# GpSimd's product with C in a selective scan: its wait for the next product with B taken out

**Trace summary.** The page is one execution under the profiler, slowest core; times in us unless marked ns, Lnnn a source line. Parts: engine busy times, 40 slices in busy tenths (PEclk is TensorE's granted clock), DMA queues, the critical chain, the costliest instruction groups (busy, mean ns, idle before and its releaser), DMA issues.

```text
span 4839.1 us, 51451 instructions; the slowest of 8 cores (4817.2 to 4839.1 us)
## 1 busy us (share of the span) xinstructions
PE 2914.4 (60%) x11792; PEld 1061.5 (22%) x11792; DVE 3541.4 (73%) x3108; ACT 2535.4 (52%) x3844; POOL 2194.7 (45%) x1062
## 2 busy tenths in 40 slices
PE   2447265473365474665574755766757667667779
PEld 0113021121021121221231212322313223222334
DVE  1122588988888888989789888888889888888111
ACT  3154467766667667665545565545445354453322
POOL 0000355555545455556456555555556555555000
PEclk8768587695587596786796967987979879889889
DMA  9834544345435343235243332342543423323454
GB/s 141 145 109 128 166 135 128 116 149 143 130 124 181 121 154 106 81 95 181 72 136 133 114 117 81 116 150 70 166 134 103 150 74 120 133 79 102 152 174 144
DMA packets 228201, 611.29 MB, mean 126 GB/s; under 512 B 22688, under 2 KB 105088, under 8 KB 217024
## 3 DMA queue, kind: packets, MB, share of 16 engines
q1 hardware_dynamic: 223104, 579.39, 38.0%
q0 software_dynamic: 4800, 28.61, 4.5%
HBM read 510.44 MB, written 140.77 MB: 135 GB/s over the span
## 4 chain that ended last, share of the span: by engine, by line
issue 29%; DVE 28%; PE 20%; ACT 10%; DMA 6%; POOL 3%; DVEq 2%; SPq 1%; another core or an unknown queue 1%; ACTq 0%; POOLq 0%
DVE r_h L1028 15%; DVE r_bt L995 8%; PE ps_w L1210 5%; POOL r_tmp L1292 3%; PE ps_w L1196 3%; PE ps_w L1170 3%; PE ps_w L1110 2%; PE ps_y L1238 2%; PE ps_w L1104 2%; DMA r_w<-wout_bf 2%; DMA r_w<-wmod 1%; ACT b_s L633 1%; ACT ps_dA L750 1%; ACT b_s L658 1%
## 5 line engine op out<-in xcount | busy, mean ns | idle before, releaser
L1292 POOL TENSOR_TENSOR r_tmp<-r_h,b_C 128x1024 bf16<-128x1024 f32 x1024 | 2175.9, 2125 | 2199.6 <-DVE r_bt L995 2196.1
L1028 DVE TENSOR_TENSOR_SCAN r_h<-ps_dA,st_h,r_bt 128x1024 f32<-128x1024 f32 x1024 | 2402.8, 2347 | 7.6 <-ACT st_h L764 7.4
L750 ACT ACTIVATE ps_dA<-r_g,c_A 128x1024 f32<-128x1024 bf16 x1024 | 1145.7, 1119 | 1474.4 <-DVE r_h L1028 1462.5
L1238 PE MATMUL ps_y<-r_tmp,c_eye 128*128 128x512 bf16 x2048 | 779.9, 471 | 1390.4 <-POOL r_tmp L1292 1199.9
L995 DVE TENSOR_TENSOR r_bt<-r_g,b_B 128x1024 bf16<-128x1024 bf16 x1024 | 702.2, 686 | 13.5 <-DMA b_B<-bc_hbm 13.3
L1238 PEld LDWEIGHTS ps_y<-r_tmp,c_eye 128*128 128x128 bf16 x2048 | 152.3, 101 | 1908.9 <-issue 1880.4
L1196 PE MATMUL ps_w<-b_t,r_w 128*128 128x512 bf16 x2048 | 488.6, 391 | 33.6 <-ACT b_t L704 33.6
L1210 PE MATMUL ps_w<-b_u,r_w 128*128 128x512 bf16 x2048 | 491.6, 393 | 0.0
L1104 PE MATMUL ps_w<-b_u,r_w 128*128 128x512 bf16 x1024 | 263.5, 404 | 133.9 <-DVE b_s L876 79.8
L876 DVE SCALAR_TENSOR_TENSOR b_s<-b_s,ps_w 128x512 bf16<-128x512 f32 x128 | 87.1, 680 | 298.0 <-ACT b_s L633 236.7
L1196 PEld LDWEIGHTS ps_w<-b_t,r_w 128*128 128x128 bf16 x2048 | 204.6, 100 | 293.9 <-issue 66.6
(11 more groups left out here) (123 smaller groups left out, 2549.9 us busy)
## 6 DMA issues: line engine op xcount, KB each, us to landing
r_w<-win_bf SPq DMA_DIRECT2D x128, 640.0 KB, 4.9
r_w<-w2q_bf SPq DMA_DIRECT2D x144, 512.0 KB, 4.0
r_g<-g_hbm SPq DMA_DIRECT2D x64, 1024.0 KB, 6.3
r_w<-w1q_bf SPq DMA_DIRECT2D x128, 512.0 KB, 3.5
g_hbm<-b_u SPq DMA_DIRECT2D x128, 256.0 KB, 2.4
r_w<-wout_bf SPq DMA_DIRECT2D x64, 512.0 KB, 4.1
b_u<-xs SPq DMA_DIRECT2D x32, 512.0 KB, 8.8
g_hbm<-b_s SPq DMA_DIRECT2D x128, 128.0 KB, 4.0
```

The source lines that it names most:

```text
L750: act.activation(ps_dA[u % 2][:], r_g[j % 2][:, 0:SS], AF.Exp, scale=c_A[:, g * NS + n:g * NS + n + 1]).then_inc(s_dA, 1)
L1028: dve.tensor_tensor_scan(r_h[u % 3][:], ps_dA[u % 2][:], r_bt[u % 3][:], st_h[:, col:col + 1], op0=OP.mult, op1=OP.add).then_inc(s_scan, 1)
L1238: mm = pe.matmul(ps_y[:, hh * 512:(hh + 1) * 512], c_eye[:], r_tmp[v % 4][:, hh * 512:(hh + 1) * 512], start=(n == 0), stop=False)
L1292: pool.tensor_tensor(r_tmp[v % 4][:], r_h[v % 3][:], b_C16[:, n * SS:(n + 1) * SS], OP.mult).then_inc(s_tmp, 1)
```

**Starting point.**

- time, median of 2 runs: 4850.66 us (4841.12 to 4860.2)
- time of the profiled execution: 4840.6 us
- span of the profiled execution: 4839.1 us
- VectorE busy: 3541.4 us (73%)
- TensorE busy, weight loads aside: 2914.4 us (60%)
- ScalarE busy: 2535.4 us (52%)
- GpSimd busy: 2194.7 us (45%)
- VectorE busy from 430 to 4,300 us (most of the scan): 3262.6 us of 3,870 us
- GpSimd idle before the product with C: 2199.6 us

**Reference program.**

```python
def step(h, inp):
    u_t, dt_t, B_t, C_t = inp
    dA = jnp.exp(dt_t[:, :, None] * A)
    h = dA * h + (dt_t * u_t)[:, :, None] * B_t[:, None, :]
    y = jnp.einsum('bdn,bn->bd', h, C_t)
    return (h, y)
...
y = y * jax.nn.silu(res)
return y @ W_out + b_out + x
```

**Change tried.** One wait is taken out of GpSimd's loop. The product with C of unit v waits only for its own scan, besides the waits for its output buffer and for C.

```diff
@@ pool_program
                 if v >= 4:
                     pool.wait_ge(s_ymm, v - 3)
                 pool.wait_ge(s_scan, v + 1)
-
-                pool.wait_ge(s_bt, min(u + 2, NU))
                 pool.tensor_tensor(r_tmp[v % 4][:], r_h[v % 3][:], b_C16[:, n * SS:(n + 1) * SS], OP.mult
                                    ).then_inc(s_tmp, 1)
```

**Predicted.** VectorE was taken to set the pace in the scans; 740 us of blocking, less 200 us absorbed by idle time and 60 us gained on TensorE, gave +480 us: 5,330 us, range 5,090 to 5,600 us.

**After the run.** The edit cost 10.4% of the run time.

The kernel after takes 5371.43 us (median of 2 runs, 5346.72 to 5396.15) against 4850.66 us before: a ratio of 1.1041, 95% interval 1.0955 to 1.1126. The ratios in this document compare fast runs, those in which the cores of neither die show a clearly lower granted clock and a longer time, and they differ somewhat from the quotient of two medians (here 1.1074).

A forecast was written before the change was run, and what follows sets the result against it.

The forecast's parts named there:

- What bounds, and the cause: Scan stretch: VectorE sets the pace, 3,262.6 of 3,870 us busy; GpSimd's product with C, moved forward, meets the product with B.
- Who comes first: After each scan: a product with B following at once should win; behind a background step, GpSimd gets in first.
- The price of a unit that pays: Between scans with a background step: about 1.2 us becomes nearly 2.9 us, costing 1.6 us a unit.
- How many units pay: Scans with a background step behind them: about 36 of 79 in three stretches, so some 460 of 1,024; 740 us.
- The deductions: Off the 740 us: 200 us of VectorE's idle time absorbing the wait, 60 us from TensorE getting its product earlier.
- Sum: Whole kernel: blocking of 740 us less the deductions gives +480 us, so 5,330 us.
- The other side: VectorE's idle time swallows all blocking and the earlier product with C shortens the background chain: about 4,800 us.
- That GpSimd would win the race also where no step lies between: Units where the product with B follows the scan at once: if GpSimd starts first there too, time passes 6,000 us.

**Why the prediction was right in its time, and where its sum was off.**

**What bounds, and the cause: right.** The prediction let VectorE set the pace, and expected GpSimd's product with C, moved to the end of its own scan, to meet VectorE's product with B and hold it up. That is what happened: the main cause of the loss is that GpSimd's product with C, once it no longer waited, could start in front of VectorE's product with B where a background step came between the scan and that product, and held it up, or held the step itself. The mean of the product with B went from 686 to 1,126 ns. With the wait put back only in the 633 of 1,023 units with such a step the kernel took 4853.61 us, against 4853.29 us for the kernel before on the same chip; with it put back in the other 390 alone, 5390.31 us. With GpSimd's product replaced by two fills that start as early but read nothing, it took 4861.39 us, and no product with B was over 694 ns.

**Who comes first: right where no step lies between.** The prediction said that a product with B straight behind its scan would win. In the 390 units of this kind on core 1 the interval from scan to scan is 2.869 us, of 2.871 before, and GpSimd takes 2.41 us in the mean for 2.12. The Trainium skill has this as a rule (SBUF — State Buffer, "Who interferes with whom"): a VectorE instruction with two SBUF inputs contends with a GpSimd instruction that reads SBUF, not with one that only writes it, and the one that starts first keeps the shared ports until it ends. The kernel with the fills agrees, and so do the two orders after the change: with the product with B in front GpSimd takes 2.42 us, with GpSimd in front the product with B takes 2.32 us for 0.69.

**The price of a unit that pays: right.** 1.6 us was taken: the time between two scans was to go from 1.2 to nearly 2.9 us, with GpSimd's 2.12 us in it. After the change such a unit took 5.08 us, of 3.44 before: +1.64 us. Held products with B were 1.71 us longer in the mean, and all units that paid grew by 1.54 us in the mean.

**How many units pay: wrong.** The prediction counted 36 of 79 scans in three stretches of the timeline and made 460 units with a step of it; there are 633. And it let each of them pay. Only 337 did, counting on core 1 the instructions that took over 0.3 us longer than before: 263 products with B (449 us) and 74 other instructions of VectorE (106 us), such as the clamps of weight pieces and the products with the gate. That is 555 us, where the prediction had 740 us. Most of the units that have a step and pay nothing are of two kinds. Where the step is only the bf16 clamp of 0.28 us, the product with B starts just before GpSimd does (in 105 of 108 units): 3.09 us before and 3.11 after. Where VectorE was idle for more than 1.6 us before the change, GpSimd was nearly always through in time: of these 162 units 8 had a held instruction, and together they gained 22 us.

**The deductions: wrong in size.** 200 us of idle time were to absorb part of the wait, and 60 us were to come from TensorE getting GpSimd's product earlier. Between the scans VectorE's idle time fell only from 566 to 508 us, and an early start where nobody is held gained nothing: with the early start kept only in the 390 units without a step the time stayed at a ratio of 0.9992 (0.9949 to 1.0035). The idle time did its work in another way: most of it sits in units that don't pay at all, and the units that pay had 0.22 us each before, in the mean.

**Sum.** The prediction had 740 - 260 = +480 us; measured on core 1 it is +501 us in the units with a step, about the 555 us held less 53 us of idle time in these units. The number of units that pay was too high and the deductions were too large, and the two errors nearly cancel: that the sum came so near is luck. The time of 5371.43 us is 41 us over the 5,330 us forecast. It is the median of 5396.15 and 5346.72 us, and the first of these runs has something that the prediction didn't: behind the last scan core 6 needed 423 us at a granted clock of 0.78, where core 1 needed 369 us at 0.90 before and 367 us at 0.91 after. In the second run no core was so low in the mean, and it is 17 us over the forecast.

**The other side.** That idle time would swallow all the blocking was the strongest way to another result. It did so only in the 162 units with over 1.6 us of it, while 398 of the 633 units had less than 0.5 us and account for +484 us. That GpSimd would win the race also where no step lies between, past 6,000 us, didn't happen: those 390 units kept their time.

**What to carry to other kernels.**

Before a wait between two engines is taken out as needless, look at what it keeps apart: here it kept GpSimd's reading out of the way of VectorE's instructions with two SBUF inputs, and it put that reading under the scan, which reads PSUM and one large tile of SBUF and isn't disturbed. In the kernel after, on core 1, the 497 scans that had a GpSimd product beside them for over 1.9 us took 2.337 us in the mean, and the 520 scans with none beside them 2.338 us. A wait can be there for the ports and not for the data, and then no dependence shows it. To price it, split the units by what stands between the event and the exposed instruction, count them over the whole program (a few stretches gave 46% of units with a step, the program has 62%), and set the idle time against each unit, not against the sum.

**What the runs showed of the hardware.**

- An instruction that is held counts as busy. The product with B shows 2.32 us and GpSimd's product 2.42 us, with no idle time before the product with B for it (13.6 us over 1,024 products, 13.4 of it for a DMA); only the mean duration and the gap to the undisturbed 0.69 and 2.12 us give it away.
- Moving the exposed instruction out of the way hands the price on. With the product with B moved ahead of the background steps, the kernel took 5235.47 us in its one run, and bf16 clamps with one input, which were at 281 ns, took 1,418 ns in the mean, so in place clamps from SBUF to SBUF are held as well; a multiply of a PSUM and an SBUF tile is not (685 ns, of 680 before). Writing alone is enough to hold the f32 clamp of 128x1024: with GpSimd only filling its tile, 28 of 64 took 845 ns or more, of 694 in the median. The Trainium skill names this group too (SBUF — State Buffer, "Who interferes with whom"): one-source instructions such as `tensor_scalar`, when they run in a mode that uses both ports, contend with GpSimd. That these clamps are held agrees with it; the mode itself is not in the traces.
- The one that waits isn't always the next. With the product with B moved ahead of the steps, GpSimd waited behind it and was passed by a second product of two SBUF tiles:

```profile
2379.25 0.67 DVE L995 TENSOR_TENSOR r_bt<-r_g,b_B 128x1024 bf16<-128x1024 bf16 x1
...
2379.48 3.02 POOL L1290 TENSOR_TENSOR r_tmp<-r_h,b_C 128x1024 bf16<-128x1024 f32 x1 [0.42 <-DVE r_h L1028]
2379.83 0.69 DVE L1016 TENSOR_TENSOR r_yg<-r_yg,r_g 128x1024 bf16<-128x1024 bf16 x1
...
```

GpSimd needs 3.02 us here instead of 2.12, as both products go before it. In the trace before, at 1189.96 us, it got in between two such instructions: 2.38 us for GpSimd, and 2.60 us for the product with B behind it. What decides was not tried.
- The granted clock of TensorE was lower in the slower kernel, 0.73 to 0.76 by core against 0.80 before. Its cause stays open; the kernel in which GpSimd only fills its tile had 0.77 to 0.79 and was as fast as before.
